# Layer 0 of a two-layer block: stream additions on VectorE, a third buffer for group weights, unused products in the first norm

## The diff under test

Unused products are added in the first norm. The output product of a finished batch is added to the stream by VectorE from PSUM, where a ScalarE copy to SBUF and a GpSimd addition stood before. Group weights get a third buffer, in a part of `xnT_all` that the layer has finished with; groups 0 and 1 have their weights loaded ahead of the scatter's end. Stages 2 to 6 take two groups each (mid and behind), where the number alternated between one and two.

```diff
+        def unused_halves(pe, n):
+            for _ in range(n):
+                pe.matmul(psum[:, 2, 256:512], onesb[:, 0:P], onesb[:, 0:256], start=True, stop=True,
+                          skip_group_check=True)
         def setup_pe(pe):
             pe.wait_ge(s_pool, 2)
             unused_products(pe, 28)
             pe.wait_ge(s_const, 2)
+            unused_products(pe, 8)
             norm_transposes(pe, 0, 0)
             norm_transposes(pe, 0, 1)
+            unused_halves(pe, 8)
             pe.wait_ge(s_w, 16 * N_W)
...
             for b in range(B):
                 norm_logits(pe, 0, b)
                 if b + 2 < B:
+                    unused_halves(pe, 5)
                     norm_transposes(pe, 0, b + 2)
...
-        a_w = view(S)
...
+        g_w.append(xnT_all[:, :].rearrange("p (b n) -> p b n", b=B)[:, 4:8, W:W + 2 * C]
+                   .rearrange("p j (a c) -> p j a c", a=2))
...
         def group_loads(sp):
             sp.wait_ge(s_w2, 16 * N_W2)
             sp.wait_ge(s_seta, N_SETA)
+            sp.wait_ge(s_slot, 1)
+            for grp in range(2):
+                group_weights(sp, grp)
             sp.wait_ge(s_sc, 16 * NT)
+            sp.wait_ge(a_k, B)
             for grp in range(NGR):
-                group_load(sp, grp)
-
-        def group_load(sp, g):
+                group_rows(sp, grp)
+                if grp >= 2:
+                    group_weights(sp, grp)
+
+        def group_rows(sp, g):
             if g >= 2:
                 sp.wait_ge(g_xTp, g - 1)
                 sp.wait_ge(g_idr, g - 1)
             sp.dma_start(g_x[g % 2], ...).then_inc(g_ld[g % 2], 16)
-            if g >= 2:
-                sp.wait_ge(g_yr, g)
+
+        def group_weights(sp, g):
+            if g >= 3:
+                sp.wait_ge(g_yr, g - 1)
             for j in range(4):
                 e = sp.value_load(expert[0:1, 0, 4 * g + j:4 * g + j + 1], min_val=0, max_val=E - 1)
-                sp.dma_start(g_w[g % 2][:, j, :, :], ...).then_inc(g_wl[g % 2], 16)
+                sp.dma_start(g_w[g % 3][:, j, :, :], ...).then_inc(g_wl[g % 3], 16)
...
     state_pe, ahead of the output product:
-                pe.wait_ge(b_w, b + 1)
+                pe.wait_ge(b_xu, b + 1)
...
     state_act:
-            if three:
-                b = batch(three)
-                act.wait_ge(b_wo, b + 1)
-                act.wait_ge(b_xu, b + 1)
-                act.activation(a_w, psum[:, 7, :], ACT.Copy).then_inc(b_w, 1)
...
     state_dve, after the statistics of "two" and ahead of the numbers of mid:
+            if three:
+                b = batch(three)
+                v.wait_ge(b_wo, b + 1)
+                xb = x_all[:, b * T:(b + 1) * T, :]
+                v.tensor_tensor(xb, xb, psum[:, 7, :].rearrange("p (t c) -> p t c", t=T), ALU.add).then_inc(b_xu, 1)
...
     state_pool, between group_pool(g, mid) and group_pool(g, behind):
-            if three:
-                b = batch(three)
-                g.wait_ge(b_w, b + 2)
-                alone(g)
-                xb = x_all[:, bass.ds(b * T, T), :]
-                g.tensor_tensor(xb, xb, a_w.rearrange("p (t c) -> p t c", t=T), ALU.add).then_inc(b_xu, 1)
...
     states:
-                if k > FIRST and nxt <= NGR:
+                if k >= 2 and nxt <= NGR:
                     mid, nxt = nxt, nxt + 1
-                if (k - FIRST) % 2 == (1 if k > FIRST else 0) and k >= FIRST and nxt < NGR:
+                if k >= 2 and nxt < NGR:
                     behind, nxt = nxt, nxt + 1
```

More of the change, by code:

```diff
@@ L807, in build @@
         a_rest = sem("a_rest")
-        (b_kh, b_g, b_gs, b_gt, b_gts, b_st, b_bd, b_out, b_ve, b_sq, b_rl, b_on, b_oTp, b_oTs, b_wo, b_w, b_xu) = (
+        (b_kh, b_g, b_gs, b_gt, b_gts, b_st, b_bd, b_out, b_ve, b_sq, b_rl, b_on, b_oTp, b_oTs, b_wo, b_xu) = (
             sem(n) for n in ("b_kh b_g b_gs b_gt b_gts b_st b_bd b_out b_ve b_sq b_rl b_on b_oTp b_oTs b_wo "
-                             "b_w b_xu").split())
+                             "b_xu").split())
         (g_xTp, g_xTr, g_yp, g_yr) = (sem(n) for n in "g_xTp g_xTr g_yp g_yr".split())
@@ L814, in build @@
         g_idr = sem("g_idr")
-        g_wl = [sem(f"g_wl{r}") for r in range(2)]
+        g_wl = [sem(f"g_wl{r}") for r in range(3)]
         g_sc = [sem(f"g_sc{r}") for r in range(GID)]
@@ L832, in group_load @@
                 g_ld[g % 2], 16)
-            if g >= 2:
-                sp.wait_ge(g_yr, g)
+        def group_weights(sp, g):
+            if g >= 3:
+                sp.wait_ge(g_yr, g - 1)
             for j in range(4):
                 e = sp.value_load(expert[0:1, 0, 4 * g + j:4 * g + j + 1], min_val=0, max_val=E - 1)
-                sp.dma_start(g_w[g % 2][:, j, :, :].rearrange("p a c -> p (a c)"),
+                sp.dma_start(g_w[g % 3][:, j, :, :].rearrange("p a c -> p (a c)"),
                              mix0_e[:, bass.ds(e, 1), :, :].rearrange("p o a c -> p (o a c)")).then_inc(
-                    g_wl[g % 2], 16)
+                    g_wl[g % 3], 16)
         def group_pe_transposes(pe, n):
@@ L850, in group_pe_products @@
         def group_pe_products(pe, n):
-            r = n % 2
-            pe.wait_ge(g_wl[r], (n // 2 + 1) * 64)
+            pe.wait_ge(g_wl[n % 3], (n // 3 + 1) * 64)
             pe.wait_ge(g_xTr, n + 1)
@@ L855, in group_pe_products @@
             for j in range(4):
-                mm = pe.matmul(psum[:, 3, j * C:(j + 1) * C], g_xT[:, j * P:(j + 1) * P], g_w[r][:, j, 0, :], start=True,
+                mm = pe.matmul(psum[:, 3, j * C:(j + 1) * C], g_xT[:, j * P:(j + 1) * P], g_w[n % 3][:, j, 0, :], start=True,
                                stop=True)
@@ L885, in group_results @@
             group_scattered(v, n - GY)
-            v.tensor_tensor(g_y[n % GY], psum[:, 3, :].rearrange("p (j c) -> p j c", j=4), g_w[n % 2][:, :, 1, :],
+            v.tensor_tensor(g_y[n % GY], psum[:, 3, :].rearrange("p (j c) -> p j c", j=4), g_w[n % 3][:, :, 1, :],
                             ALU.add).then_inc(g_yr, 1)
@@ L1141, in state_pool @@
             group_pool(g, mid)
-            if three:
-                b = batch(three)
-                g.wait_ge(b_w, b + 2)
-                alone(g)
-                xb = x_all[:, bass.ds(b * T, T), :]
-                g.tensor_tensor(xb, xb, a_w.rearrange("p (t c) -> p t c", t=T), ALU.add).then_inc(b_xu, 1)
             group_pool(g, behind)
-        FIRST = 2
         def states(eng, stage):
@@ L1156, in one_of @@
                 return (n, 0) if 0 <= n < count else None
-            mid = behind = None
             nxt = 0
@@ L2037, in _ @@
             for s, n in [(a_uqr, 2), (a_zqr, 2), (a_ukr, 2),
-                         (a_nsu, 2), (a_nsq, 1), (a_red, 1), (b_w, 1), (b_xu, 1), (g_yr, 1)]:
+                         (a_nsu, 2), (a_nsq, 1), (a_red, 1), (b_xu, 1), (g_yr, 1)]:
                 v.sem_inc(s, n)
```

## What the kernel has to compute

```python
x = L0_attn_x                                    # 8 x 512 x 128, float32
xn = _layernorm(x, axis=-1)
x = x + _L0_attn_ref(xn, ...) + _L0_ffn_ref(xn, ...)
# _L0_attn_ref, from the features q, ks (normalised) and vs on:
states = jnp.einsum('kbhnd,kbhne->kbhde', ks, vs)
state = jnp.prod(states, axis=0)
out = jnp.einsum('bhnd,bhde->bhne', q, state)
out = (out - mu) * jax.lax.rsqrt(var + 1e-05) * ln_g + ln_b
out = out @ Wo.T + bo
# _L0_ffn_ref: each token through the one expert of 8 that its router picks
top1 = jnp.argmax(probs, axis=-1)
y_all = jnp.einsum('bsd,eod->bseo', x, expert_w) + expert_b
y = jnp.take_along_axis(y_all, top1[:, :, None, None], axis=2)[:, :, 0, :]
out = y * weights[:, :, None]
# layer 1 follows on the new x: windowed and latent attention, and a top-2 expert network
```

## Where the time went without the edit

| what | value |
|---|---|
| time, median of 3 runs | 717.67 us (713.77 to 717.88) |
| profiled execution, its own time | 713.9 us |
| its span | 710.8 us |
| PE, PEld busy | 539.9 us (76%), 433.2 us (61%) |
| DVE, ACT, POOL busy | 398.0 us (56%), 295.3 us (42%), 274.7 us (39%) |
| mean granted TensorE clock | 0.823 |

### Profiler output for the unedited kernel

The page is one execution under the profiler, slowest core; times in us unless marked ns, Lnnn a source line. Parts: engine busy times, 40 slices in busy tenths (PEclk is TensorE's granted clock), DMA queues, the critical chain, the costliest instruction groups (busy, mean ns, idle before and its releaser), DMA issues.

```text
span 710.8 us, 19789 instructions
## 1 busy us (share of the span) xinstructions
PE 539.9 (76%) x7188; PEld 433.2 (61%) x7188; DVE 398.0 (56%) x1073; ACT 295.3 (42%) x754; POOL 274.7 (39%) x331
## 2 busy tenths in 40 slices
PE   7868758476525936776765779999989998999866
PEld 4846547476524712435334569788878977877745
DVE  6577757465349375622721764654656465555682
ACT  3416614232216331312310447555575655556430
POOL 7325662644673005553453103231322323132490
PEclk8568969787855575665855999999999999999996
DMA  9999113433315001110010035241432524141297
GB/s 238 205 229 176 42 52 118 140 99 97 105 49 167 21 2 34 40 38 29 29 35 31 9 100 183 82 159 52 145 111 89 172 87 147 61 147 61 37 163 165
DMA packets 80236, 70.10 MB, mean 99 GB/s; under 512 B 7604, under 2 KB 65779, under 8 KB 80142
## 3 DMA queue, kind: packets, MB, share of 16 engines
q1 hardware_dynamic: 62528, 50.87, 26.6%
q0 software_dynamic: 15072, 16.90, 10.5%
q10 hardware_dynamic: 2542, 1.08, 0.6%
HBM read 22.73 MB, written 23.22 MB: 65 GB/s over the span
## 4 chain that ended last, share of the span: by engine, by line
PE 57%; DVE 18%; issue 10%; ACT 7%; another core or an unknown queue 5%; DMA 2%; POOL 1%; DVEq 1%; ACTq 0%; SPq 0%; POOLq 0%
PE psum L1887 8%; PE psum L1876 7%; PE psum L1374 7%; PE psum L1419 3%; PE psum L1429 3%; PE psum L588 2%; PE psum L1397 2%; PE psum L1308 2%; PE psum L919 2%; PE psum L1290 2%; PE psum L1389 2%; PE psum L1404 2%; PE psum L582 1%; PE psum L1023 1%
## 5 line engine op out<-in xcount | busy, mean ns | idle before, releaser
L1949 POOL DMA_INDIRECT ydram<-xnT_all,f_id x71 | 69.4, 978 | 187.9 <-DVE f_id L1922 110.3
L759 POOL DMA_INDIRECT sorted<-xr_all,slot x96 | 95.5, 995 | 102.9 <-DVE arena L1665 58.6
L1907 ACT ACTIVATE xr_all<-psum,b1T 128x128 f32<-128x128 f32 x284 | 81.5, 373 | 31.3 <-PE psum L1876 25.3
L1887 PE MATMUL psum<-w,xr_all 128*128 x568 | 77.0, 279 | 3.7 <-DVE xnT_all L1930 3.5
L1876 PE MATMUL psum<-xr_all 128*128 128x128 f32 x568 | 75.9, 277 | 0.0
L1887 PEld LDWEIGHTS psum<-w,xr_all 128*128 128x128 f32 x568 | 69.0, 192 | 5.8 <-issue 5.5
L1876 PEld LDWEIGHTS psum<-xr_all 128*128 128x128 f32 x568 | 69.0, 192 | 3.0 <-issue 2.3
L1930 DVE TENSOR_TENSOR xnT_all<-psum,b_bc 128x128 f32<-128x128 f32 x71 | 20.7, 291 | 82.7 <-PE psum L1887 54.0
L1374 PE MATMUL psum<-arena,mix 32*32 32x256 f32 x1024 | 53.6, 451 | 13.3 <-issue 9.5
L904 POOL DMA_INDIRECT ydram<-xnT_all,arena x40 | 40.6, 1016 | 35.4 <-DVE xnT_all L886 20.1
L1659 DVE COPY_PREDICATED psum<-later,psum 128x512 f32<-128x512 int32 x32 | 22.2, 694 | 44.2 <-PE psum L1374 31.8
(11 more groups left out here) (285 smaller groups left out, 1194.6 us busy)
## 6 DMA issues: line engine op xcount, KB each, us to landing
xr_all<-arena SPq DMA_DIRECT2D x71, 256.0 KB
arena<-mix SPq DMA_DIRECT2D x40, 128.0 KB
sorted<-pre_row SPq DMA_DIRECT2D x1, 4680.0 KB
xnT_all<-sorted SPq DMA_DIRECT2D x18, 260.0 KB
x_all<-ydram POOLq DMA_DIRECT2D x16, 256.0 KB, 9.8
sorted<-pre_row SPq DMA_DIRECT2D x1, 2600.0 KB, 22.1
arena<-sorted SPq DMA_DIRECT2D x10, 260.0 KB
x_all<-in_L_attn_x_dram SPq DMA_DIRECT2D x8, 256.0 KB, 7.2
```

What stands on the lines that cost most here:

```text
L759: g.indirect_dma_start(out=dst, out_offset=bass.IndirectOffsetOnAxis(ap=slot[:, choice, t:t + 1], axis=0), in_=xr_all[:, t, :], in_offset= ...
L1887: mm = pe.matmul(psum[:, 3, 0:C], f_hT[n % 3][:, j * P:(j + 1) * P], w2[:, bass.ds(e * FC + j, 1), :].rearrange("p a f -> p (a f)"), start ...
L1907: ins = act.activation(f_hT[n % 3][:, j * P:(j + 1) * P], psum[:, 1 + rr % 2, j * P:(j + 1) * P], ACT.Relu, bias=b1T[:, bass.ds(e * FC + j ...
L1949: g.indirect_dma_start(out=ydram, out_offset=bass.IndirectOffsetOnAxis(ap=f_id[rr][:, 1:2], axis=0), in_=f_y[rr % 4], in_offset=None, boun ...
```

## Expected

In layer 0's state stages no engine was taken as full; ScalarE's waits behind GpSimd's scatters bounded them, with scatters (52 us) and SyncE's issues (about 13 us per stage) as floor. 717.7 - 16 + 1 = 703 us, range 691 to 715.

## Timing with the edit

The edit cost 1.2% of the run time.

The changed kernel took 726.94 us (median of 10 runs, 721.11 to 732.88), the kernel before 717.77 us (10 runs, 713.21 to 723.30): a ratio of 1.0116, 95% interval 1.0071 to 1.0161. It is slower by 1.2%. The profiled execution of the changed kernel took 717.92 us, at the fast end of its runs, with a span of 715.9 us against 710.8. So whole spans of two single profiles say little here, and I compare stretches of equal work.

A forecast was written before the change was run, and what follows sets the result against it.

The forecast's parts named there:

- the price of the unused products: First norm: 30 unused halves cost 6 us at half clock, up to 6 us back if clock lifts; 1 us lost.
- The full-clock figure of 3 us: First norm on TensorE: the 30 unused halves were estimated to cost 3 us at full clock.
- 16 us gained in the state stages: Layer 0 state stages: 60% of ScalarE's 26.5 us of unnamed waits counted as gained, the rest returning as weight waits.
- The other side: First norm and state stages: norm 6 us longer, stages gain nothing, 724 us; chance of slower 0.08.
- VectorE's addition: State stages: one 128x512 addition from PSUM, about 0.7 us, replaces ScalarE's copy (0.60 us) and GpSimd's addition (1.09 us).
- The four weight issues of a group: State stages, SyncE: four issues took 6.42 us, so two groups per stage need about 13 us.

## Review

### Why the prediction was wrong

**The main cause, which the prediction did not have.** The change is slower because its 46 unused products (92 TensorE instructions) move all later TensorE instructions to other positions in the 16 KB blocks of 256 in which they are loaded. At the new positions TensorE stops for want of instructions inside the dense runs of small matmuls of layer 1, code that the diff leaves alone. From the first expert product of layer 1 to the end the profile grew from 281.5 to 292.8 us; TensorE's idle time there with no releaser from 3.5 to 11.6 us, its busy time for the same matmuls from 254.2 to 260.9 us, as the granted clock fell after stops (0.64 in the four microseconds behind one stop, 1.00 in the kernel before). With 46 products of 16 columns added to the kernel before, in a gap where TensorE had nothing to do, it took 730.92 us against 721.16 (ratio 1.0170); with 128 of them, one whole block, 714.09 against 715.40 (0.9979); with 174, again 1.0164. And the changed kernel with 82 added, so that the sum is a whole block, came to 1.0006 of the kernel before, from 1.0116. The link from position to time is shown by these runs. The place of the stops is shown by counting: at 44 of the 48 stops of over 0.6 us with no releaser, from 400 us on in all eight traces, the number of TensorE records before the stop is the same remainder of 256 (190 to 194). That a block's load is the thing waited for rests on timing: these 44 stops ended 2.2 to 3.3 us after such a load started, the four longest of the changed kernel 2.2 to 2.4 us. Why a load starts only when TensorE is 1 to 15 records short of the border, as at these four, is not shown.

**The step that failed: the price of the unused products.** The prediction took 6 us for 30 of the 46 products at half clock, up to 6 us back if they lifted the clock, and booked 1 us lost. The clock was not lifted, it stayed at 0.50; the 30 took 5.5 us, close to their price at half clock, but the first feature product started only 2.4 us later, because part of them filled time in which TensorE had been idle. The full-clock figure of 3 us did not follow from the row it named: 0.38 us for a 512-column product gives 0.19 for a half and 5.7 us for 30. And the 16 other products, ahead of these 30, had no term. But the products had a second price, their number, and it was the larger one: alone on the kernel before they cost a ratio of 1.0165, 11 to 12 us, where the sum had 1. A product was costed by its columns, and not at all as two instructions in a stream that every later stretch reads.

**The second step that failed: 16 us gained in the state stages.** The prediction took ScalarE's 26.5 us of waits without a named releaser for waits on GpSimd, which had a run of scatters ahead of its stream addition, and counted 60% of them as gained. With the GpSimd addition and the ScalarE copy gone, ScalarE still idled 27.1 us on unnamed releasers in the same stretch, now partly before another copy. The trace of the kernel before already spoke against it: the instruction of ScalarE that waits for the GpSimd addition of the batch before had passed at 133.79 us, 6 us ahead of the copy at 139.78 us; the copy itself waits for TensorE's output product, whose record ended at 134.0 us and whose semaphore went up at 139.75. This copy waited for TensorE's signal, and not for the addition. What holds that signal for 5.7 us is open, and no run here tries it: a run of scatters (the last from 138.07 to 139.05 us) and SyncE's four weight issues (134.04 to 140.46 us) went on at the same time. Without the unused products, the rearranged state stages gave a ratio of 0.9968 (0.9929 to 1.0007), some 2.3 us where the sum had 16, and not clear of zero. So this term was 14 us too high and that of the products 10 to 11 us too low; together they are the distance from the forecast of 703 us to the measured 726.94.

**The other side was named with a wrong mechanism.** The prediction gave 724 us to a norm 6 us longer and stages that gain nothing. The time came near it, 726.94 us, but by luck: the norm lost 2.4 us, and the rest came from layer 1. That the stages gain next to nothing was the part of it that held. The measured parts account for the whole: 1.0165 for the products alone times 0.9968 for the stages alone is 1.0132, inside the interval of the whole change, 1.0071 to 1.0161.

**What held.** VectorE's addition was put at about 0.7 us and took 0.68 us. The four weight issues of a group, priced at 6.42 us from the kernel before, took 6.04 us for one group in the changed kernel.

### What to carry to other kernels

In a long unrolled kernel whose TensorE code has dense runs of small matmuls, as here, an added or removed instruction is a change of layout for all code behind it. Before a change of 1 or 2% is believed or rejected, pad it to a whole block of instructions (here 256, 128 matmuls with their weight loads) and time it again: the changed kernel went from 1.0116 to 1.0006 that way. Only this one kernel was tried. When a profile loses time in code that the diff does not touch, compare TensorE's waits on "issue" between equal stretches of work, and see whether they moved to new lines.

And a wait that ends when some engine finishes is not yet a wait for it: look at which semaphores the waiting instruction names and when each went up.

### What the runs showed of the hardware

- TensorE's instructions come in packets of 16,384 bytes during the run, one for some 256 instructions. Loads never started less than 3.28 us apart in the eight traces, and a TensorE stopped at a border went on 2.2 to 3.3 us after a load's start (44 stops).
- 92 added instructions of next to no work cost a ratio of 1.0170 (730.92 us against 721.16), 256 of them cost nothing that can be told from noise (0.9979, 0.9942 to 1.0015), 348 again 1.0164.
- A stop of 2.04 us cost more than itself: the 16 expert products behind it took 1.71 and 1.29 us per eight, against 0.89 and 0.89 us in the kernel before; the mean granted clock over four microseconds behind it was 0.64 against 1.00.
- TensorE was full from 25 to 38 us of the norm with 66 matmuls and stayed at a granted clock of 0.50.
